# Moving copies, reciprocals, a bias and statistics between and along the engines of a two-block transformer kernel, with idle transposes at its edges

## What was changed

Rotary steps: the copy of the second half of v goes from ScalarE's next step to the end of VectorE's step; the third bank's products come ahead of the first reciprocals, and the two sums change places; the bias goes to the end of GpSimd's step. Rotary entry: the statistics of the last two MLP results, the layer norm of the fifth sequence and GpSimd's powers move behind the second sequence's rotations, whose last sum goes from GpSimd to VectorE. Plain steps: the fourth q/k copy goes from VectorE to ScalarE, VectorE's `center` comes ahead of `keys(2)`, ScalarE's third exponentials ahead of the attended copy, GpSimd's second scaling ahead of the lower part, and TensorE's output projection ahead of the turn. TensorE gets nine idle transposes near the start and forty at the rotary entry. One lag constant is split in two of the same value.

```diff
-WARM = (12, 2)
-ATTEND_LAG = 1
-OUT_LAG = 1
-PLAIN_FILLS = (..., "V1", "TURN", "OUT")
+WARM = (12, 2, 9, 40)
+PLAIN_LAG, ROTARY_LAG = 1, 1
+PLAIN_FILLS = (..., "V1", "OUT", "TURN")
...
# GpSimd, rotary entry
-                            for i in range(QK):
+                            for i in range(QK - 1 if e == 1 else QK):
                                 rotated(st, st, e, e % 2, e - e % 2, i)
                             if not e:
                                 for b in range(2, SLOTS):
                                     input_lower(st, b, b)
+                            if e == 1:
                                 for b in range(NB - 2, NB):
                                     new_inv_std(stages[st["s"] - 1], b)
# GpSimd, plain step
+                    norm(*now, 1)
                     lower(*now)
-                    norm(*now, 1)
# GpSimd, rotary step
-                    bias(*now)
                     spread(*now)
                     sums(*now, 0)
                     sums(*now, 1)
                     norm(*now, 0)
+                    bias(*now)
# ScalarE, plain step
                     values(*now, 0)
+                    exp(*now, 2)
                     attended(*now, 1)
-                    exp(*now, 2)
                     exp(*now, 3)
+                    qk(*now, 3)
                     values(*now, 1)
# ScalarE, rotary step
-                    before = earlier(*now, 1)
-                    if before:
-                        values(*before, 1)
# VectorE
+            def copy_v(st, b, par, half, src_bank):
+                nk, kfirst = st["nk"], st["kfirst"]
+                dve.wait_ge(v_ready, b * 2 + (kfirst * 2 + half + 1))
+                wait(dve, o_ready, b * 2 + (kfirst - 1) * 2)
+                dve.tensor_copy(v[0:nk, par, BANK * half:BANK * (half + 1)],
+                                bank[src_bank][0:nk, :]).then_inc(v_copied[half], 1)
# VectorE, rotary entry
-                        if st["rot"] and not e:
+                        if st["rot"] and e == 1:
+                            rotated(st, st, e, e % 2, e - e % 2, QK - 1)
                             for b in range(NB - 2, NB):
                                 result_statistics(stages[st["s"] - 1], b)
                             layer_norm(st, SLOTS, 0)
# VectorE, plain step
+                    center(*now)
                     keys(*now, 2)
-                    center(*now)
                     attended(*now, 0)
                     inverse(*now, 0)
                     peaks(*now, 3)
-                    keys(*now, 3)
# VectorE, rotary step
                     products(*now, 1)
+                    products(*now, 2)
                     inverse(*now, 0)
-                    products(*now, 2)
                     attended(*now, 1)
                     products(*now, 3)
+                    sums(*now, 2)
                     sums(*now, 3)
-                    sums(*now, 2)
+                    values(*now, 1)
# TensorE, first stage's entry, behind the first two turns
+                    if st["s"] == 0:
+                        for _ in range(WARM[2]):
+                            pe.transpose(bank[7][:, 0:P], ident[:, :], ident[:, :])
                     pe.wait_ge(lo_done, 3 * parted.index(st) + (1 if st["s"] == 0 else 3))
# TensorE, rotary entry, behind the projections
+                    if st["rot"]:
+                        pe.wait_ge(qk_copied[0], st["kfirst"] + 1)
+                        for _ in range(WARM[3]):
+                            pe.transpose(bank[0][:, 0:P], ident[:, :], ident[:, :])
# TensorE, plain step
                     values(*now, 1)
+                    finish(*now)
                     feed(*now)
-                    finish(*now)
```

More of the change, by code:

```diff
@@ L24 @@
 FLEX = 4
-WARM = (12, 2)
-ATTEND_LAG = 1
-OUT_LAG = 1
-PLAIN_FILLS = ("T0", "T1", "Q0", "Q1", "T2", "T3", "V0", "Q2", "O0", "O1", "Q3", "V1", "TURN", "OUT")
+WARM = (12, 2, 9, 40)
+PLAIN_LAG, ROTARY_LAG = 1, 1
+PLAIN_FILLS = ("T0", "T1", "Q0", "Q1", "T2", "T3", "V0", "Q2", "O0", "O1", "Q3", "V1", "OUT", "TURN")
 ROTARY_FILLS = ("T0", "T1", "Q0", "T2", "T3", "V0", "Q1", "Q2", "O0", "O1", "Q3", "V1", "TURN", "OUT")
@@ L212, in two_blocks_kernel @@
                 st["nk"] = J if st["cross"] else N
+                st["lag"] = ROTARY_LAG if st["rot"] else PLAIN_LAG
                 st["lead"], st["fore"] = (2, 0)
@@ L281, in emptied @@
             if name in ("O0", "O1"):
-                return off(st, b, -ATTEND_LAG) and (o_copied[i], b + (k0 + 1 - ATTEND_LAG))
+                return off(st, b, -st["lag"]) and (o_copied[i], b + (k0 + 1 - st["lag"]))
             if name == "OUT":
-                return off(st, b, -OUT_LAG) and (x_done, b + (s0 + 1 - OUT_LAG))
+                return off(st, b, -st["lag"]) and (x_done, b + (s0 + 1 - st["lag"]))
             if name in ("V0", "V1"):
@@ L510, in spread @@
                 def spread(st, b, slot):
-                    late = off(st, b, -OUT_LAG - 1)
+                    late = off(st, b, -st["lag"] - 1)
                     if late:
@@ L713, in attended @@
                 def attended(st, b, slot, half):
-                    done = off(st, b, -ATTEND_LAG)
+                    done = off(st, b, -st["lag"])
                     if done:
@@ L1048, in attended, with values @@
                 def attended(st, b, slot, half):
-                    done = off(st, b, -ATTEND_LAG)
+                    done = off(st, b, -st["lag"])
                     if done:
                         copy_o(*done, slot % 2, half)
+                def values(st, b, slot, half):
+                    its = off(st, b, st["fore"])
+                    if its:
+                        copy_v(*its, (slot + st["fore"]) % 2, half, flex(st, slot, f"V{half}"))
                 def peaks(st, b, slot, c_):
@@ L1302, in attend @@
                     last = pe.matmul(bank[flex(st, par, f"O{half}")][r * DH:(r + 1) * DH, k * N:(k + 1) * N],
-                                     v[0:nk, (par - ATTEND_LAG) % 2, h * DH:(h + 1) * DH], probsT[0:nk, c_, at_, :],
+                                     v[0:nk, (par - st["lag"]) % 2, h * DH:(h + 1) * DH], probsT[0:nk, c_, at_, :],
                                      start=True, stop=True)
@@ L1457, in finish @@
                 def finish(st, b, slot):
-                    done = off(st, b, -OUT_LAG)
-                    after = mlp_after(st, b, NB + OUT_LAG - 1)
+                    done = off(st, b, -st["lag"])
+                    after = mlp_after(st, b, NB + st["lag"] - 1)
                     if after:
```

## What the kernel has to compute

```python
# block 0 (per sequence)
x = attn(ada_ln(x), ada_ln(x), q1, k1, v1, o1) + x
x = attn(ada_ln(x), context, q2, k2, v2, o2) + x
h = ada_ln(x); x = (a * gelu(gate)) @ w2 + b2 + x        # a, gate = split(h @ w1 + b1)
# block 1: q and k are turned by rotary angles
x = attn_rope(adaln(x), adaln(x), sa_wq, sa_wkv, sa_wo) + x
x = attn_rope(adaln(x), ln(context), ca_wq, ca_wkv, ca_wo) + x
x = gelu(adaln(x) @ w1 + b1) @ w2 + b2 + x
# attn: softmax(q k^T / 8) v, all heads, then @ wo + bo
# rope, per head: re = xe*cos - xo*sin; ro = xe*sin + xo*cos
```

## Baseline

| what | value |
|---|---|
| median of 3 runs | 3462.61 us (3462.04 to 3463.6) |
| the profiled execution | 3462.25 us, span 3460.4 us |
| TensorE busy | 3418.0 us (99%) |
| TensorE weight loads | 3141.8 us (91%) |
| VectorE busy | 2686.3 us (78%) |
| ScalarE busy | 2699.1 us (78%) |
| GpSimd busy | 1904.3 us (55%) |
| chain that ended last | PE 97%, issue 1%, POOL 1%, ACT 1% |

### Profiler output for the unedited kernel

One profiled execution on the slowest core, in us unless ns is written; L12 is line 12 of the kernel. 1 busy time (PEld: TensorE's weight loads), 2 busy tenths in 40 slices (PEclk: granted clock), 3 DMA queues, 4 the chain that ended last, 5 costly groups with the idle time before them and its releaser, 6 DMA issues.

```text
span 3460.4 us, 118892 instructions
## 1 busy us (share of the span) xinstructions
PE 3418.0 (99%) x39075; PEld 3141.8 (91%) x39075; DVE 2686.3 (78%) x7136; ACT 2699.1 (78%) x11030; POOL 1904.3 (55%) x2124
## 2 busy tenths in 40 slices
PE   9999999999999999999989999999999999999999
PEld 8999999999999999999979988898899999999989
DVE  7777777777777777777878888888888888888843
ACT  6777777777777777776667777777888888888878
POOL 4444444444444444445566666666666666666644
PEclk9999999999999999999999999999999999999999
DMA  6000000000000000000000000000000000000001
GB/s 148 0 0 0 0 0 0 0 18 2 0 0 0 0 0 0 0 13 13 0 2 0 0 0 0 0 0 0 10 9 1 0 0 0 0 0 0 1 13 37
DMA packets 32845, 23.16 MB, mean 7 GB/s; under 512 B 12834, under 2 KB 29284, under 8 KB 32740
## 3 DMA queue, kind: packets, MB, share of 16 engines
q1 hardware_dynamic: 32451, 20.76, 2.4%
q10 hardware_dynamic: 288, 1.05, 0.1%
HBM read 17.61 MB, written 4.19 MB: 6 GB/s over the span
## 4 chain that ended last, share of the span: by engine, by line
PE 97%; issue 1%; POOL 1%; ACT 1%; DVE 0%; POOLq 0%; DVEq 0%; ACTq 0%
PE bank L1289 14%; PE bank L1234 14%; PE bank L1302 14%; PE bank L1312 13%; PE bank L1236 11%; PE bank L1235 11%; PE bank L1279 7%; PE bank L1265 7%; PE bank L1334 3%; PE bank L1227 1%; ACT probs L657 0%; PE bank L1229 0%; POOL probs L446 0%; POOL h_lo L459 0%; DVE rot_mul L985 0%
## 5 line engine op out<-in xcount | busy, mean ns | idle before, releaser
L657 ACT ACTIVATE probs<-bank,neg_max 128x128 f32<-128x128 f32 (+1 forms) x4096 | 1448.2, 401 | 114.7 <-DVE neg_max L944 108.4
L446 POOL TENSOR_TENSOR probs<-probs,inv_sum 128x1024 f32<-128x1024 f32 (+1 forms) x512 | 943.3, 1842 | 478.7 <-DVE inv_sum L951 478.7
L657 ACT ACTIVATION_READ_ACCUMULATOR probs<-bank,neg_max 128x1 f32 x4096 | 1004.6, 245 | 0.0
L944 DVE TENSOR_REDUCE neg_max<-bank 128x4 f32<-128x512 f32 (+1 forms) x1024 | 655.3, 661 | 163.6 <-PE bank L1279 157.5
L985 DVE TENSOR_TENSOR rot_mul<-bank,turns 128x512 f32<-128x512 f32 (+1 forms) x1024 | 646.9, 673 | 7.8 <-PE bank L1236 3.7
L666 ACT ACTIVATE probsT<-bank 120x512 f32<-120x512 f32 (+1 forms) x640 | 377.6, 618 | 279.4 <-PE bank L1289 278.0
L1289 PE MATMUL bank<-ident,probs 128*128 128x128 f32 (+1 forms) x4096 | 586.7, 276 | 6.2 <-POOL probs L446 4.8
L472 POOL TENSOR_TENSOR qT<-rot_mul 128x512 f32<-128x512 f32 x256 | 328.5, 1283 | 404.3 <-DVE rot_mul L985 404.3
L459 POOL TENSOR_TENSOR h_lo<-hT,h_hi 128x128 fp32r<-128x128 f32 x384 | 200.7, 523 | 634.0 <-ACT h_hi L622 344.7
L1302 PE MATMUL bank<-probsT,v 128*64 128x128 f32 (+1 forms) x8192 | 504.1, 276 | 4.7 <-ACT probsT L666 4.1
L1312 PE MATMUL bank<-w_o,oT 128*128 128x128 f32 x4096 | 500.0, 275 | 1.4 <-ACT oT L673 1.4
(11 more groups left out here) (131 smaller groups left out, 6884.2 us busy)
## 6 DMA issues: line engine op xcount, KB each, us to landing
out<-x_all SPq DMA_DIRECT2D x64, 64.0 KB, 1.5
ctx_all<-in_ctx SPq DMA_DIRECT2D x1, 2880.0 KB, 32.8
w_o<-in_L_xcond_o_w SPq DMA_DIRECT2D x2, 512.0 KB, 12.4
rot_mul<-in_L_xcond_sa_wkv SPq DMA_DIRECT2D x2, 512.0 KB, 4.2
w<-in_L_xcond_ff_w SPq DMA_DIRECT2D x3, 256.0 KB, 4.2
w<-in_L_xcond_ca_wkv SPq DMA_DIRECT2D x2, 384.0 KB, 3.4
rot_mul<-in_L_xcond_q ACTq DMA_DIRECT2D x1, 512.0 KB, 3.9
rot_mul<-in_L_xcond_k ACTq DMA_DIRECT2D x1, 512.0 KB, 5.9
```

The lines of the kernel that those rows point to most:

```text
L446: pool.tensor_tensor(pg, pg, r, ALU.mult).then_inc(p_ready, 1)
L657: last = act.activation(probs[:, c_, k, 0:nk], bank[c_][:, k * nk:(k + 1) * nk], ACT.Exp, bias=neg_max[:, par, h:h + 1], accum_out=row_sum ...
L944: dve.tensor_reduce(neg_max[:, par, HC * c_:HC * c_ + HC], bank[c_][:, 0:HC * st["nk"]].rearrange("p (h j) -> p h j", h=HC), AX_X, ALU.max ...
```

## Expected

The prediction took TensorE to bound the kernel nearly everywhere, so only the edges could move: 1.8 + 1.6 + 1.0 - 0.4 = 4.0 us less, giving 3458.6 us, between 3453 and 3464.5.

## Timing with the edit

The kernel now needs 0.5% less time.

The changed kernel takes 3444.77 us (median of 5 runs, 3443.29 to 3445.99), against 3462.04 us for the kernel before beside it (5 runs, 3460.5 to 3463.6). The ratio is 0.995, with a 95% interval of 0.9939 to 0.9961: 17.3 us less, a half per cent, about four times what was forecast.

A forecast was written before the change was run, and what follows sets the result against it.

The forecast's parts named there:

- the edges: Kernel start, entry and run-out of the rotary stages: the only places where time could move, 4.0 us gained in sum.
- The claim on the steps: Rotary and plain steps: with no matmul taken out and TensorE busy throughout, the change cannot shorten the steady state.
- the rotary entry: Start of the rotary stages: 1.8 us gained by statistics, layer norm and last-sum edits, 1.6 us by forty idle transposes.
- the v copy: Rotary steps: one more VectorE copy of 0.68 us per step still fits; moving copies cannot shorten the steady state.
- The forecast share of VectorE's time: Rotary steps of about 12.3 us: VectorE, busy for about 10.65, would be 92% busy with the extra copy.
- The feared case: Rotary steps: extra copy delays second reciprocal and GpSimd's scaling; TensorE waits 0.15 us in 128 steps, 19 us; slower: 0.06.
- the shorter chain: Rotary entry: statistics and layer norm go behind the rotations, VectorE takes the last sum from GpSimd; 1.8 us gained.
- the clock: Rotary entry: forty idle transposes cover about 4.5 us of TensorE's gap and should keep the granted clock; 1.6 us gained.
- The nine transposes at the start: Kernel start: they fill a 2.07 us gap, after which 24 products ran at twice their time; 1 us gain counted.
- The run-out: End of the rotary stages: a reciprocal now stands behind a copy, giving back about 0.4 us.

## Review

### Why the prediction was wrong

The forecast was 3458.6 us, a gain of 4 us at the edges and none in the steps; the measured time is 3444.77, below its range. The claim on the steps failed; of the edges the rotary entry came as forecast.

**What failed: that the change cannot shorten the steady state, since TensorE is busy all through it.** This rested on 447.01 us busy of 450 in the middle of a rotary stage and 400 of 400 in a plain one, and it gave the exchange of rotary products and reciprocal on VectorE no price. Yet the rotary self-attention fell from 782.46 to 771.65 us between its first and its last output projection, without a matmul taken out. The main cause of the measured outcome is the place of one reciprocal on VectorE. It stood ahead of the third bank's rotary products and waited there 0.24 us for ScalarE's exponentials; the products then freed their PSUM bank at 2204.00, and TensorE's second v group, which takes the same bank four fills later, started at 2204.05. In each of 48 steps in the middle of the stage it starts 55 to 57 ns after those products end; its first product is 0.07 us late by this and its second 0.17. With the products put ahead of the reciprocal, and nothing else, the kernel takes 3447.31 us against 3463.38. With that one line undone in the changed kernel it takes 3456.16 against 3444.77. The same order of work also brings the k sums forward against TensorE's step, on which the scores of every second step wait: 712 ns from transposes to scores before, 581 with the line alone. Together that is some 0.24 us a step, and the stage became 12.5 us shorter with the line alone.

The waits were not seen because a fp32r product of 256 columns is drawn 0.28 us long while the next follows at 0.11 to 0.12. A start that comes 0.18 us after the one before still falls within the bar before it, and the second v product, 0.33 us after the first, within the first one's bar of 0.50. So the v group's lateness leaves no idle time at all. The scores' wait leaves 0.12 us at most in every second step, 1.6 of the 3 us that were missing from the 450 and that the prediction passed over. What the view did show was the form of the bars: the first matmul of the delayed group is 0.50 us long and 0.39 when it is on time. The Trainium skill, page "Perfetto Trace Analysis", section "Identifying the Most-Contended Engine", says that the matmul busy share is a poor measure of how near a kernel is to its limit, since matmuls are pipelined. The trace agrees: the busy time of that window was 447.01 us before and 447.74 after, and the stage still became 1.4% shorter.

**What was priced at nothing in the plain stages.** The edits of the plain steps, alone in the kernel before, bring the two stages from 759.58 and 761.58 to 758.98 and 758.96 us, 3.2 us together, again inside steps that show TensorE busy for 400 of 400 us. Where in those edits it lies stays open.

**What held: the v copy has neither a price nor a gain that shows.** The copy of the second half of v, moved from ScalarE to VectorE, was forecast to change nothing, and VectorE had room for it. Alone it leaves the kernel at 3462.73 us against 3463.38. The forecast share of VectorE's time was 92%; the trace has 420.67 of 450, 93%. The feared case, in which the copy delays the second reciprocal and costs 0.15 us a step, did not come.

**What held: the rotary entry.** Forecast were 1.8 us from the shorter chain and 1.6 us from the clock, 3.4 together. The stretch from the last entry projection to the second step's scores fell from 20.56 to 17.39 us, 3.2; without the forty idle transposes it is 18.82, so the clock's part is 1.4 and the chain's 1.7. The four kernels without these edits have 20.6 to 21.3 us here and the three with all of them 17.4 to 17.9. After 7.72 us of idling the granted clock was 0.57 from 1747 to 1752 us, a mixture of its two levels (1.2 and 2.4 GHz), and the scores took 3.72 us; after 4.53 us of transposes and 1.72 us of idling it was 1.00 and they took 2.07.

**Terms that no run settles.** The nine transposes at the start were counted at 1.0 us. The first output projection came 0.7 us earlier, but the four kernels measured with these transposes differ there by 1.8 us among themselves (39.7 to 41.5) and lie where the four without them lie (39.8 to 41.5). The run-out was charged 0.4 us; from the last output projection to the end the kernel took 123.40 us and now takes 123.31, where the kernels measured here spread from 121.9 to 123.6.

**How the sum comes out.** Start 0.7, plain stages 3.3, MLP and entry 2.2, rotary self-attention 10.8, rotary cross-attention 0.8, end 0.1: 17.9 us of the span, of which the start, the rotary cross-attention and the end are within scatter. Of this the forecast had the edges alone. The parts do not simply add: with the products ahead and nothing else the rotary self-attention takes 769.94 us, 1.7 less than in the whole change.

### What to carry to other kernels

When an engine's bars overlap, read the distance from start to start, not idle time: lay one step's starts over the next kernel's, and look for a first matmul of a group that is longer than the same one in another kernel (the first v group's is 0.48 us long in all kernels here, so one group is no measure of another). Then ask of each group which engine empties the bank it takes, and whether that engine has something ahead of the emptying that waits for a third engine; if the order can be exchanged, the wait goes without any work being saved.

### What the runs showed of the hardware that was not expected

VectorE's k sums and GpSimd's bias slow each other where they overlap. In the kernel before the bias takes 0.46 us and the two sums 1.29 (0.68 each); in the changed kernel the bias stands behind the scaling and falls on the sums. GpSimd's timeline of the changed kernel:

```profile
2192.52 0.90 POOL L434 TENSOR_TENSOR x_all<-x_all,b_L_xcond_sa_bo 128x128 f32 x1
```

and VectorE's:

```profile
2192.40 1.57 DVE L1001 TENSOR_TENSOR kT<-rot_mul 128x512 f32<-128x512 f32 x2
2193.89 0.68 DVE L973 COPY v<-bank 128x512 f32<-128x512 f32 x1
```

The bias takes twice as long and the sums 0.28 us longer; so it is in all steps of the stage (bias 0.45 us before and 0.90 after, the second sum 0.68 and 0.94). With the reciprocal put back ahead of the products, the bias begins about 0.24 us ahead of the sums instead of 0.13 behind their start: then it takes 0.46 us, and the first sum, which comes into it, 0.77. So it is the later of the two that waits. This fits the 1.7 us by which the rotary self-attention is longer in the whole change than with the products ahead alone, and the even steps' scores, at 647 ns against 581; putting the bias back was not tried. The Trainium skill, page "SBUF — State Buffer", section "SBUF: two separate sides", says that VectorE, when it reads two SBUF inputs, and GpSimd, when it reads SBUF, share a pair of ports that the one that starts first holds for its whole instruction. The trace agrees as far as it goes: the sums and the bias read SBUF operands alone, the bias grew from 0.46 to 0.90 us where it started behind a sum, and stayed at 0.46 where it started ahead.
